# Reordering VectorE's low halves and result copies in windowed attention

**Trace summary.** One profiled execution on the slowest core, in us unless ns is written; L12 is line 12 of the kernel. 1 busy time (PEld: TensorE's weight loads), 2 busy tenths in 40 slices (PEclk: granted clock), 3 DMA queues, 4 the chain that ended last, 5 costly groups with the idle time before them and its releaser, 6 DMA issues.

```text
span 358.1 us, 7338 instructions; the slowest of 8 cores (353.5 to 358.1 us)
## 1 busy us (share of the span) xinstructions
PE 320.4 (89%) x2604; PEld 184.9 (52%) x2604; DVE 268.2 (75%) x628; ACT 262.7 (73%) x777; POOL 243.2 (68%) x266
## 2 busy tenths in 40 slices
PE   4998988997999779899999998999899989997874
PEld 4884665655656556887332344434444435443433
DVE  2688777787788553365999869798889888988774
ACT  1247776876776655216946399999999999999992
POOL 6342876556553543867999606778787878787985
PEclk9999999999999898989999999999999999999999
DMA  6351040431303011103000000000000010000000
GB/s 144 122 108 43 4 46 3 86 56 32 58 0 59 1 31 31 32 0 90 0 0 23 2 0 24 2 22 16 24 15 22 16 24 16 22 17 23 15 4 29
DMA packets 9433, 11.26 MB, mean 31 GB/s; under 512 B 1578, under 2 KB 7604, under 8 KB 9396
## 3 DMA queue, kind: packets, MB, share of 16 engines
q1 hardware_dynamic: 8304, 10.17, 13.5%
q10 hardware_dynamic: 1092, 0.61, 0.7%
HBM read 3.69 MB, written 1.06 MB: 13 GB/s over the span
## 4 chain that ended last, share of the span: by engine, by line
PE 42%; ACT 31%; DVE 20%; DMA 3%; issue 3%
ACT junk L1360 11%; ACT z_ring L1372 8%; PE ps L799 6%; PE ps L678 4%; PE ps L486 4%; ACT big L1256 4%; DVE z_ring L1173 3%; PE ps L488 3%; PE ps L487 3%; DVE big L994 3%; DVE mx L993 2%; PE ps L795 2%; PE ps L493 2%; PE ps L854 2%; ACT big L1245 2%
## 5 line engine op out<-in xcount | busy, mean ns | idle before, releaser
L1520 POOL TENSOR_TENSOR acc<-z_ring,acc 128x512 f32<-128x512 f32 x69 | 87.9, 1273 | 23.0 <-ACT z_ring L1372 16.7
L1173 DVE SCALAR_TENSOR_TENSOR z_ring<-ps,ssq,rows_bc 128x256 f32<-128x256 f32 x208 | 86.3, 478 | 1.8
L1360 ACT ACTIVATE junk<-ps 128x256 f16<-128x256 f32 x208 | 80.7, 460 | 1.1 <-PE ps L857 0.8
L1372 ACT ACTIVATE z_ring<-z_ring 128x1024 f32<-128x1024 f32 x51 | 58.5, 1152 | 0.0
L1360 ACT ACTIVATION_READ_ACCUMULATOR junk<-ps 128x1 f32 x208 | 56.9, 286 | 0.0
L1453 POOL TENSOR_TENSOR big<-big,rz 128x512 f32<-128x512 f32 (+1 forms) x25 | 25.6, 1025 | 42.5 <-DVE rz L1008 42.4
L854 PE MATMUL ps<-big,ot 128*128 128x512 f16 x104 | 39.5, 380 | 7.1 <-DVE z_ring L1173 7.1
L855 PE MATMUL ps<-big,ot 128*128 128x512 f16 x104 | 39.4, 379 | 0.0
L1002 DVE TENSOR_TENSOR big<-ps,big 128x256 f16<-128x256 f32 (+1 forms) x25 | 10.4, 419 | 28.1 <-ACT big L1262 28.1
L1256 ACT ACTIVATE big<-ps 64x512 f32<-64x512 f32 x49 | 28.7, 585 | 3.2 <-PE ps L648 2.9
L1510 POOL TENSOR_TENSOR z_ring<-w_taps,feat 128x512 f32<-128x512 f32 x20 | 27.0, 1374 | 5.8 <-ACT feat L1299 5.8
(11 more groups left out here) (207 smaller groups left out, 814.5 us busy)
## 6 DMA issues: line engine op xcount, KB each, us to landing
z_ring<-z_ring SPq DMA_DIRECT2D x6, 256.0 KB, 4.2
ot_mix<-ot SPq DMA_DIRECT2D x16, 96.0 KB, 2.2
out<-out_sb SPq DMA_DIRECT2D x8, 128.0 KB, 2.1
feat<-in_w_qkv SPq DMA_DIRECT2D x1, 768.0 KB, 8.6
res_even<-z_ring SPq DMA_DIRECT2D x3, 256.0 KB, 4.0
w_taps<-taps_apart SPq DMA_DIRECT2D x12, 64.0 KB, 3.4
res_odd<-z_ring SPq DMA_DIRECT2D x3, 256.0 KB, 4.2
x_pix<-in_x ACTq DMA_DIRECT2D x4, 128.0 KB, 4.8
```

Of the source, the lines that this page charges most:

```text
L1173: last = V.scalar_tensor_tensor(z_ring[:, slot, u, at], ps[:, pair_bank(2 * p + u), at], ssq[:, slot, 2, n:n + 1], rows_bc[:, 0, :], ALU.m ...
L1360: last = A(junk[:, g % 4 * 2 + o, :], ps[:, pair_bank(g), o * C:(o + 1) * C], ACT.Square, accum_out=ssq[:, g // 2 % ZR, 0, n:n + 1])
L1372: A(z, z, ACT.Prelu, alpha=NEG_SLOPE).then_inc(S["l_ready"], 1)
L1520: G.tensor_tensor(acc[:, u, :], *terms, ALU.add).then_inc(S["l_added"], 1)
```

**Timings so far.**

| what | value |
|---|---|
| time, median of 3 runs | 358.33 us (357.33 to 378.44) |
| the profiled execution | 359.85 us |
| its span on the slowest core (core 0) | 358.1 us |
| spans of the 8 cores | 353.5 to 358.1 us |
| PE busy | 320.4 us (89%) |
| DVE busy | 268.2 us (75%) |
| ACT busy | 262.7 us (73%) |
| POOL busy | 243.2 us (68%) |
| mean granted TensorE clock, core 0 / core 3 | 0.983 / 1.000 |

**Task.**

```python
x = x + _L0_conv_ref(_gn(x), w_qkv, w_out, b_out, rel_h, rel_w)
x = x + _L1_conv_ref(_gn(x), ...)

# inside _L0_conv_ref, with k = 8, s = 4, heads = 8, nH = nW = 7
qkv = jnp.einsum('bnwlc,oc->bnwlo', xv, w_qkv)
...
dots = jnp.einsum('bnwlhd,bnwmhd->bnwhlm', q, kk) * scale
...
attn = jax.nn.softmax(dots, axis=-1)
out = jnp.einsum('bnwhlm,bnwmhd->bnwlhd', attn, v).reshape(B, nH, nW, L, C)
out = jnp.einsum('bnwlc,oc->bnwlo', out, w_out) + b_out
res = jnp.zeros_like(x).at[:, Ai, Aj, :].add(out)
```

**Change tried.**

`NS` is 4. In slot t VectorE makes the low half of the attended values of step t-4 instead of t-3, right behind the subtraction of the maximum instead of at the end of the slot. A band's result, which VectorE copied at the end of slot t of `RESULT_SLOT`, is copied in slot t+1, behind that subtraction and the low half. The last slot (t = 24) in addition makes up for the step left over.

```diff
                 if t == 0:
                     for n in range(NS):
                         first_low(1, n)
+                if t >= NS:
+                    out_low(t - NS)
+                if t - 1 in RESULT_SLOT:
+                    copy_result(RESULT_SLOT[t - 1], USES[RESULT_SLOT[t - 1]])
                 if t >= 1:
                     invert(t - 1)
                 for band, n in COPIED.get(t, []):
                     projection_low(band, n, USES[band, n])
-                if t >= 3:
+                if t == ALL_STEPS - 1:
+                    invert(t)
                     out_low(t - 3)
                 if t == ALL_STEPS - 1:
-                    invert(t)
-                if t in RESULT_SLOT:
                     copy_result(RESULT_SLOT[t], USES[RESULT_SLOT[t]])
                 rows_of_step(t)
```

**After the run.** The kernel now needs 2.5% less time.

The changed kernel takes 350.12 us (median of 6 runs, 349.97 to 377.77); the kernel before, run beside it, 359.81 us (median of 6, 357.33 to 378.44). The ratio is 0.9749, with a 95% interval of 0.9714 to 0.9784: faster by 2.5%. The highest value on each side comes from an execution in which the cores of one die ran at a much lower granted clock, and the comparison leaves those out.

What follows compares the result with a forecast made beforehand. The prediction took TensorE, fed late by a loop tying VectorE to ScalarE, to bound the attention stage. Of 9.8 us of waits, 2 and 1 us come back, leaving about 7 us off: 351.5 us, range 347 to 356 us.

Steps and rivals of the forecast that it cites:

- The loop over VectorE and ScalarE: Attention stage: VectorE and ScalarE take turns, 3.94 us from one maximum to the next; VectorE idles 19.2 us for ScalarE's copies.
- The bound of the gain by TensorE's own waits in the stage: Attention stage, 46 to 147 us: at most TensorE's 9.8 us of waits (6.3, 2.3 and 1.2 us) can go.
- What the moved work gives back: At band starts, low half and result copy delay VectorE's later work: some 2 us over five bands; ScalarE's limit about 1 us.
- The way to no gain: Work moved ahead of the projection's low halves (1.11 us per band) lengthens their 6.3 us wait equally; time stays about 357 us.
- The sum: Whole change, attention stage: 9.8 us of waits less 2 us and 1 us given back, about 7 us off.

**Why the prediction was right.**

Forecast were 351.5 us (347 to 356) and about 7 us off; measured were 350.12 us and 9.7 us off. The larger half of the chances (0.51) had stood on a change of less than 2%, and it was 2.5%.

The main cause of the gain is that VectorE's subtraction of the maximum no longer stands behind ScalarE's last copy of the slot. Before, VectorE made the low half of that very copy ahead of the next maximum, and its list is worked off in order, so the two engines took turns: 3.94 us from one maximum to the next (127.29 to 131.23 us), while the scores for it had been ready since 129.25 us. TensorE's own work in a plain slot is 3.4 us (46.10 to 49.47 us in the changed kernel). With the wait for ScalarE put back into the changed kernel, and nothing else, it took 356.83 us instead of 350.12 us.

The stage, from the scores of slot 3 (the first slot that the change touches) to its last store, in the profiled execution of each kernel, us:

| kernel | time against the kernel before | cores at full clock in the stage | cores whose clock fell in it |
|---|---|---|---|
| before | 1 | 105.5 to 105.6 (3 cores) | 106.4 to 108.0 (5) |
| before, matmuls put into TensorE's waits | 0.9953 | 105.5 to 105.6 (8) | none |
| before, only the copy of the result moved | 0.9949 | 104.9 to 105.0 (5) | 106.2 to 106.3 (3) |
| changed, wait for ScalarE's copy put back | 0.9954 | 105.2 (4) | 106.3 to 106.4 (4) |
| before, low half a step further back, still at the slot's end | 0.9856 | 102.5 (8) | none |
| changed | 0.9749 | 97.6 to 97.7 (8) | none |
| changed, copy of the result left in its place | 0.9719 | 97.0 (8) | none |

- The loop over VectorE and ScalarE, read from the chain of waits and from 19.2 us of idle time ahead of the low halves: right. The idle time is gone in the changed kernel (0.0 us in the stretch that corresponds), and the chain runs over TensorE alone from 46.1 to 72.6 us.
- The bound of the gain by TensorE's own waits in the stage: right in kind, read too small. The forecast had 9.8 us, from the slowest core, and left out 0.6 us behind the last copy. On core 3, whose clock stayed at 2.4 GHz, the same waits with that one are 11.3 us, and 3.6 to 3.8 us are left on the cores of the changed kernel. That is 7.5 to 7.7 us less, and the stage is 7.9 us shorter at full clock (105.6 to 97.65 us), where the forecast had 7.
- What the moved work gives back, taken as 2 us for VectorE and 1 us for ScalarE: right in sum (3.6 us of waits are left), half right in kind. TensorE waits 1.4 us for the projection's low halves; the rest is 1.6 us for GpSimd, which gets its inverted sums later in the slot (behind 0.42 us of low half and 0.60 us of copy ahead of the longer of the two waits), and the old 0.6 us. None is for ScalarE, so that term missed.
- The way to no gain, that the work moved ahead would lengthen the wait for the projection's low halves as much: it did not, that wait fell from 6.3 to 1.4 us. VectorE now starts its slot so much sooner that 1.11 us more ahead of the low halves are covered but for one or two bands.
- The term that was missing is TensorE's clock. On five of the eight cores of the profiled execution before, the granted clock fell to the 1.2 GHz level once or twice between 116 and 140 us, after waits of up to 1.9 us, and their stage took up to 108.0 instead of 105.6 us. After the change it fell on none of them in that stage. On the slowest core of each kernel the stage went from 107.9 to 97.65 us: 7.9 us by the untied loop and 2.3 us by the clock; some 0.5 us of it was lost again outside the stage. With matmuls put into TensorE's waits of the kernel before, so that the clock stayed up and the loop stayed as it was, the time fell from 359.04 to 357.14 us: 1.7 to 1.9 us of the median time is the clock's, and it was no part of the forecast. That the time lies within 1.4 us of the forecast is in part luck: the loop gave more than forecast, the clock added its part, and the kernel before, run beside the changed one, stood at 359.81 us and not at the 358.33 us from which the 7 us had been taken off.
- The sum treated the two halves of the change as one. The copy of the result is no part of the gain: with the low half alone moved, the kernel took 348.98 us, and its stage was 0.7 us shorter than in the full change. And the lag has to come with the place: with the low half a step further back but still at the end of the slot it took 353.71 us, since the output projection then waited 5.3 us for it.

The Trainium skill, Perfetto Trace Analysis, section Optimization Strategy, says to find the gaps on the engine that limits a stretch, to see which instruction ends each, and to make that dependency start sooner or finish faster. The trace agrees: the gaps of TensorE that were ended by VectorE shrank from 9.2 to 2.0 us on the slowest core, and the time followed.

**What to carry to other kernels.**

An engine that works its list in order turns a wait for one instruction into a wait for all behind it: where an operation of the current step waits for another engine's last word, take it from a step further back, ahead of whatever needs it in that slot, if the buffers allow it. Look for it where a chain of waits alternates between two engines of which neither is full, while a third one, the busiest, has short waits; the sum of those short waits bounds the gain, as long as the clock holds. A copy that sits in time in which its engine would wait anyway is best left there: moved in the untied kernel, the copy of the result cost 0.7 us of the stage; moved in the kernel before, where VectorE still stood behind ScalarE, it gained 0.6 us.

**What was not expected of the hardware.**

Waits of 0.4 to 1.9 us, with TensorE busy for 7.2 to 8.1 us of each 10 us, were followed by the 1.2 GHz level on some cores and not on others of the same execution: core 0 and core 3 of the kernel before had the same wait of 1.9 us ahead of the scores, and only core 0 went down behind it, to a mean of 0.83 over 116 to 126 us. While it was down, a step's six value matmuls took 1.40 us on core 0 at 120.88 us, against 0.66 us for six of them at full clock.

A second fall, behind the stage, is there in both kernels, between 11 and 16 us after the stage's last store starts: in the kernel before between 155 and 162 us on four cores (0, 2, 4 and 6), in the changed one between 147 and 152 us on three (1, 3 and 6, at 347.9 to 348.4 us against 346.1 to 347.1 us for the others). The change took away the falls inside the stage, not this one.

The Trainium skill, TensorE: Matmul & The Clock Gate, section "A second HAM failure mode: psum-queue depth-cycling", tells of a kernel whose clock went up and down because TensorE paused for very short times between groups of matmuls. This case agrees in kind: no wait of TensorE in the attention stage was longer than 1.9 us, and with matmuls put into four of them the clock stayed at 1.00 there on all eight cores.
